# Two 4096x4096 layers as one-level Strassen products with results through DRAM, and attention by head group with its transposes on TensorE

## The diff under test

- The layers h1 and h2 are each one level of a Strassen product (the variant of Winograd) with seven block products for eight. A token half (1024) is split in two blocks of 512 tokens, inputs and outputs are split by even and odd groups of 128. For each of 16 pairs of output blocks TensorE does seven products of 16 matmuls of 128x512. VectorE makes the four weight combinations S1, S2, S3 (in place of A21) and S4 (128x2048 bf16 each), the four combinations T1 to T4 of the activations, and adds the products; ScalarE copies the first product to f32 and applies gelu.
- The seven forms of a layer's input lie in SBUF (16 x 512 columns each). The forms of the results of h1 are written to DRAM (d_frm) as they are made and loaded back over the input's forms when each has had its last use (reload). The results of h2 go to DRAM too (d_hid) and come back before w3; w3 of both halves runs after both halves of the other layers.
- Weights of h1 and h2 arrive as quarter blocks of 128x2048 into a ring of nine buffers.
- The attention is done head group by head group (16 token tiles of one group, then the next), spread over w1/w2 as well as over h1 and h2 (4 points in a step of w1/w2, 5 in a pair, 448 in all, so one unit in 7 points). The bias table is loaded once a head group, each k/v tile once. The transposes of q, k, P and the gated result are matmuls with an identity into a PSUM tile p_T, copied out by ScalarE. Buffers of most steps are single.

The diff, cut to its core:

```diff
+    STEPS = []
+    for r in range(2):
+        STEPS += [("W", r, j) for j in range(16)] + [("H", r, i) for i in range(32)]
+    first_point, n_points = [], 0
+    for (kind, _, _) in STEPS:
+        first_point.append(n_points)
+        n_points += 4 if kind == "W" else 5
+
...
+    def put(table, point, what, u):
+        table.setdefault(point, []).append((what, u))
+
+    for u in range(NU):
+        if u:
+            put(att_v, base[u], "close", u - 1)
+            put(att_t, base[u], "values", u - 1)
+            put(att_t, base[u] + 3, "gT", u - 1)
+            put(att_a, base[u] + 3, "gcopy", u - 1)
+            put(att_s, base[u] + 4, "store", u - 1)
+        put(att_v, base[u], "prod", u)
+        put(att_t, base[u], "qkT", u)
+        put(att_a, base[u], "qkcopy", u)
+        put(att_t, base[u] + 1, "scores", u)
+        put(att_v, base[u] + 1, "sums", u)
+        if u + 1 < NU:
+            put(att_s, base[u] + 2, "kvload", u + 1)
+        put(att_v, base[u] + 2, "soft", u)
+        put(att_a, base[u] + 2, "exps", u)
+        put(att_v, base[u] + 4, "weigh", u)
+        put(att_t, base[u] + 4, "PT", u)
+        put(att_a, base[u] + 4, "ptcopy", u)
+        put(att_v, base[u] + 5, "total", u)
+        if u + 2 < NU:
+            put(att_s, base[u] + 6, "load", u + 2)
...
+        def qkT(u):
+            n = u + u // 16 + 1
+            if u:
+                t.wait_ge(a_pt, u)
+                t.wait_ge(a_qk, n_qk(u))
+            t.wait_ge(q_qu[u & 1], 16 * (u // 2 + 1))
+            for c in range(2):
+                t.transpose(p_T[:, c * 128:(c + 1) * 128], s_qu[u & 1][:, c * 128:(c + 1) * 128], s_id[:, :])
+            for k, m in enumerate((n, n - 1) if u % 16 == 0 else (n,)):
+                t.wait_ge(q_kv[m & 3], 16 * (m // 4 + 1))
+                for c in range(2):
+                    c0 = 256 + k * 256 + c * 128
+                    mm = t.transpose(p_T[:, c0:c0 + 128], s_kvt[m & 3][:, c * 128:(c + 1) * 128], s_id[:, :])
+            mm.then_inc(t_tr, 1)
+
+        def gT(u):
+            t.wait_ge(v_fin, 2 * (u + 1))
+            t.wait_ge(a_pt, u + 1)
+            for c in range(2):
+                mm = t.transpose(p_T[:, 768 + c * 128:768 + (c + 1) * 128], s_gd[:, c * 128:(c + 1) * 128], s_id[:, :])
+            mm.then_inc(t_gt, 1)
+
         def scores(u):
-            i = u & 1
-            t.wait_ge(q_tr[i], 32 * (u // 2 + 1))
+            n = u + u // 16 + 1
+            t.wait_ge(a_qk, n_qk(u + 1))
             if u:
                 t.wait_ge(v_att, NV * (u - 1) + 5)
             for h in range(4):
                 r0, ch = (h % 2) * 64, h // 2
-                mm = t.matmul(p_S[:, (h % 2) * 512 + ch * 256:(h % 2) * 512 + ch * 256 + 256],
-                              qT3[i][r0:r0 + 64, ch, :], kT3[i][r0:r0 + 64, ch, :],
-                              start=True, stop=True, tile_position=(r0, 0))
+                for j in range(2):
+                    c0 = (h % 2) * 512 + ch * 256 + j * 128
+                    mm = t.matmul(p_S[:, c0:c0 + 128], qT3[r0:r0 + 64, ch, :], kT3[(n - 1 + j) & 1][r0:r0 + 64, ch, :],
+                                  start=True, stop=True, tile_position=(r0, 0))
             mm.then_inc(t_qk, 1)
 
+        def PT(u):
+            t.wait_ge(a_ex, 4 * (u + 1))
+            t.wait_ge(a_qk, n_qk(u + 1))
+            if u:
+                t.wait_ge(a_gt, u)
+            for c in range(8):
+                mm = t.transpose(p_T[:, c * 128:(c + 1) * 128], s_P[:, c * 128:(c + 1) * 128], s_id[:, :])
+            mm.then_inc(t_pt, 1)
+
         def values(u):
...
+            t.wait_ge(a_pt, u + 1)
+            if u:
+                t.wait_ge(v_fin, 2 * (u - 1) + 1)
             for h in range(4):
                 for j in range(2):
-                    mm = t.matmul(p_av[i][:, h * 64:(h + 1) * 64], PT3[i][:, 2 * h + j, :],
-                                  vb3[u % 3][:, j, h * 64:(h + 1) * 64],
+                    mm = t.matmul(p_av[:, h * 64:(h + 1) * 64], PT3[:, 2 * h + j, :],
+                                  s_kvt[(n - 1 + j) & 3][:, 256 + h * 64:256 + (h + 1) * 64],
                                   start=(h == 0 and j == 0), stop=(h == 3 and j == 1))
             mm.then_inc(t_av, 1)
...
+        def up(r, oc, w):
+            if w == 0:
+                t.wait_ge(*land_w12[r, oc])
+                if oc:
+                    t.wait_ge(a_f, 32 * r + oc)
+                elif r:
+                    t.wait_ge(a_h, a_out(31, "C11"))
+                    t.wait_ge(v_e, 5 * 31 + 4)
+            elif oc:
+                t.wait_ge(v_f, 2 * (32 * r + oc))
+            elif r:
+                t.wait_ge(v_e, 5 * 31 + 5)
+            wt = blk[b_w12[r, oc]]
+            for kc in range(8):
+                xh = blk[xh_blk[r][kc // 2]] if kc < 6 else s_stB[:, :]
+                for b in range(2):
+                    c0 = (kc & 1) * 1024 + b * 512
+                    mm = t.matmul(p_f[w][:, b * 512:(b + 1) * 512], wt[:, w * 1024 + kc * 128:w * 1024 + (kc + 1) * 128],
+                                  xh[:, c0:c0 + 512], start=(kc == 0), stop=(kc == 7))
+            mm.then_inc(t_f, 1)
+
+        def product(g, bank, what, form, start=True):
+            wt = blk[b_h[g, what]]
+            r, i = g // 32, g % 32
+            if i == 16:
+                t.wait_ge(q_F[form], 16 * (r + 1))
+            for j in range(16):
+                if i == 0 and j >= 14:
+                    if form == "B11":
+                        t.wait_ge(v_f, 2 * (32 * r + 2 * j) + 1)
+                    elif form[0] == "B":
+                        t.wait_ge(v_f, 2 * (32 * r + 2 * j + 1) + (1 if form == "B21" else 2))
+                    else:
+                        t.wait_ge(v_t, 4 * (32 * r + j) + T_AT[form])
+                if i == 16 and j == 15:
+                    if form[0] == "B":
+                        t.wait_ge(a_h, a_out(g - 1, "C" + form[1:]))
+                    else:
+                        t.wait_ge(v_t, n_t(g - 1) + T_AT[form])
+                mm = t.matmul(bank, wt[:, j * 128:(j + 1) * 128], s_F[form][:, j * 512:(j + 1) * 512],
+                              start=(start and j == 0), stop=(j == 15), skip_group_check=not start)
+            mm.then_inc(t_h, 1)
+
+        def pair(g, s):
+            r, i = g // 32, g % 32
+            X, Y = pXY[g & 1], pXY[1 - (g & 1)]
+            p0 = first_point[s]
+            attend(p0)
+            t.wait_ge(*land_h[g, "A11"])
+            if i:
+                t.wait_ge(a_h, a_out(g - 1, "C11"))
+            else:
+                t.wait_ge(a_f, 32 * (r + 1))
+            product(g, pA, "A11", "B11")
+            attend(p0 + 1)
+            t.wait_ge(v_s, 4 * g + 1)
+            if i:
+                t.wait_ge(v_e, 5 * (g - 1) + 2)
+            else:
+                t.wait_ge(v_f, 64 * (r + 1))
+            product(g, X, "S1", "T1")
+            t.wait_ge(v_s, 4 * g + 2)
+            if i:
+                t.wait_ge(v_e, 5 * (g - 1) + 4)
+            product(g, pB, "S2", "T2")
+            attend(p0 + 2)
+            t.wait_ge(v_s, 4 * g + 3)
+            if i:
+                t.wait_ge(v_e, 5 * (g - 1) + 5)
+            product(g, Y, "A21", "T3")
+            attend(p0 + 3)
+            t.wait_ge(*land_h[g, "A12"])
+            t.wait_ge(a_h, a_out(g, "P1"))
+            product(g, pA, "A12", "B21", start=False)
+            t.wait_ge(*land_h[g, "A22"])
+            t.wait_ge(v_e, 5 * g + 1)
+            product(g, pB, "A22", "T4")
+            attend(p0 + 4)
+            t.wait_ge(v_s, 4 * g + 4)
+            t.wait_ge(v_e, 5 * g + 3)
+            product(g, X, "S4", "B22", start=False)
...
+        def prod(u):
             i = u & 1
-            n0 = NV * u
             if u == 0:
                 v.wait_ge(q_bsp, 16)
                 v.wait_ge(v_init, 3 + NSP)
-
...
-            v.tensor_add(ssp3, ssp3, bsp3[:, :, 4 * g:4 * g + 4]).then_inc(v_att, 1)
+            v.tensor_add(ssp3, ssp3, bsp3[:, :, 4 * h4:4 * h4 + 4]).then_inc(v_att, 1)
             v.wait_ge(v_att, n0 + 3)
             v.tensor_add(ssp3, ssp3, mask3[:, qt, :].unsqueeze(2).broadcast_to((128, NSP, 4))).then_inc(v_att, 1)
 
-            v.wait_ge(q_tab[i], 16 * (u // 2 + 1))
-            if qt == 0:
-                v.tensor_scalar(tab3[i][:, :, 0:128], tab3[i][:, :, 0:128], s_flag[:, :], None,
-                                ALU.add).then_inc(v_fix, 1)
-                v.wait_ge(v_fix, u + 1)
...
+        def forms(n0, g11, g12, g21, g22, out):
+            v.tensor_sub(out["T1"], g12, g11).then_inc(v_t, 1)
+            v.tensor_sub(out["T3"], g22, g12).then_inc(v_t, 1)
+            v.wait_ge(v_t, n0 + 1)
+            v.tensor_sub(out["T2"], g22, out["T1"]).then_inc(v_t, 1)
+            v.wait_ge(v_t, n0 + 3)
+            v.tensor_sub(out["T4"], g21, out["T2"]).then_inc(v_t, 1)
+
...
+        def gated(r, oc):
+            v.wait_ge(t_f, tg(r, oc, 1))
+            v.wait_ge(a_f, 32 * r + oc + 1)
+            if r and oc == 0:
```

(359 more changed lines are left out.)

593 lines of the change are left out of this document (326 added, 267 removed).

## What the kernel has to compute

```python
xn = layernorm(x)
# attention branch, 16 heads of 64, 44 causal offsets (0..32, 48, 64, 96, 128, 192, ... 1536)
h = rmsnorm(xn); q, k, v = split(h @ w_qkv)
s[t, o] = q[t].k[t - o] / 8 + pos_bias[o];  a = softmax over o;  o = sum a * v[t - o]
r1 = xn + (o * sigmoid(h @ w_gate + b_gate)) @ w_out
r  = r1 + (silu(rmsnorm(r1) @ w_ffn_gate) * (rmsnorm(r1) @ w_ffn_up)) @ w_ffn_down      # 1024 -> 2816 -> 1024
# feed-forward branch, 1024 -> 4096 -> 4096 -> 4096 -> 1024
g = silu(xn @ w1.T * s1) * (xn @ w2.T * s2)
g = gelu(g @ h1.T * sh1)          # 4096 x 4096
g = gelu(g @ h2.T * sh2)          # 4096 x 4096
out = x + r + g @ w3.T * s3
```

## Baseline

| | |
|---|---|
| time, median of 3 runs | 3568.82 us (3562.24 to 3570.89) |
| the profiled execution | 3580.49 us |
| its span, slowest core | 3578.9 us (cores 3477.0 to 3578.9) |
| TensorE busy | 3355.2 us, 94% |
| VectorE busy | 1276.5 us, 36% |
| ScalarE busy | 743.5 us, 21% |
| granted TensorE clock, by core | 0.974 to 0.987 |
| DMA moved | 477.89 MB, 349610 packets, 153312 of them under 512 B |
| chain that ended last | TensorE 78%, DMA 10%, VectorE 4% |

### One profiled run, no edit

How to read it: one execution, slowest core, us unless ns; L and a number is a source line. 1 busy time by engine, 2 the same in 40 slices (tenths; PEclk the granted TensorE clock), 3 DMA queues, 4 the chain that set the end, 5 groups by cost and what they waited for, 6 DMA issues and landing times.

```text
span 3578.9 us, 40546 instructions; the slowest of 8 cores (3477.0 to 3578.9 us)
## 1 busy us (share of the span) xinstructions
PE 3355.2 (94%) x15952; PEld 1513.1 (42%) x15952; DVE 1276.5 (36%) x1517; ACT 743.5 (21%) x1201; POOL 113.8 (3%) x219
## 2 busy tenths in 40 slices
PE   2789999999997999898999898899999989999999
PEld 1334444444443444343444343344444434444444
DVE  3334111466665666562111565564000003211122
ACT  2334311222232222220011222222000001111100
POOL 0000000000000000000000000000000000000000
PEclk8899999999998999999999999999999999999999
DMA  9532363699999999998644999997445467644466
GB/s 194 143 130 82 115 115 73 116 167 184 165 184 137 182 182 173 144 176 173 126 74 77 120 178 142 154 176 131 76 77 99 78 106 177 164 79 75 76 136 183
DMA packets 349610, 477.89 MB, mean 134 GB/s; under 512 B 153312, under 2 KB 294768, under 8 KB 322032
## 3 DMA queue, kind: packets, MB, share of 16 engines
q0 software_dynamic: 30960, 223.88, 38.0%
q1 hardware_dynamic: 318464, 251.41, 32.0%
HBM read 608.88 MB, written 59.79 MB: 187 GB/s over the span
## 4 chain that ended last, share of the span: by engine, by line
PE 78%; DMA 10%; DVE 4%; SPq 4%; issue 3%; ACT 1%; DVEq 0%; ACTq 0%
PE p_f L472 69%; PE p_gm L381 6%; DMA s_PT<-s_P 4%; PE p_o L427 1%; DMA d_kv<-s_kv 1%; DMA s_kT<-d_kv 1%; DMA s_x<-x_in 1%; DVE s_xa L526 1%; DMA s_xx<-x_in 1%; DVE s_ssp L573 1%; DVE s_prod L570 1%; DMA s_ones<-ones_in 1%; SPq L964 1%; SPq L909 1%; DMA d_g<-s_gs 1%
## 5 line engine op out<-in xcount | busy, mean ns | idle before, releaser
L472 PE MATMUL p_f<-s_R,s_slab 128*128 128x512 bf16 x11264 | 2461.1, 380 | 14.6 <-DVE s_oo L670 13.3
L472 PEld LDWEIGHTS p_f<-s_R,s_slab 128*128 128x128 bf16 x11264 | 1097.6, 98 | 1344.6 <-issue 45.8
L381 PE MATMUL p_gm<-s_wm,s_xa 128*128 128x512 bf16 x1408 | 314.1, 386 | 63.5 <-ACT s_kv L732 63.0
L472 PE MATMUL p_f<-s_xn,s_slab 128*128 128x512 bf16 x1408 | 306.7, 381 | 4.9 <-ACT s_hatt L806 4.9
L784 ACT ACTIVATE s_R<-p_f,s_cst 128x1024 bf16<-128x1024 f32 x128 | 142.5, 1113 | 774.2 <-PE p_f L472 773.4
L670 DVE SCALAR_TENSOR_TENSOR s_oo<-p_f,s_cst,s_xx 128x1024 f32<-128x1024 f32 x16 | 20.6, 1285 | 659.6 <-DMA s_xx<-x_in 510.0
L381 PEld LDWEIGHTS p_gm<-s_wm,s_xa 128*128 128x128 bf16 x1408 | 138.9, 99 | 237.9 <-issue 78.4
L472 PEld LDWEIGHTS p_f<-s_xn,s_slab 128*128 128x128 bf16 x1408 | 138.3, 98 | 173.2 <-issue 8.7
L662 DVE SCALAR_TENSOR_TENSOR s_R<-p_f,s_cst,s_R 128x1024 bf16<-128x1024 f32 x64 | 82.2, 1284 | 361.8 <-PE p_f L472 361.8
L767 ACT ACT_TABLE_LOAD x64 | 82.1, 1283 | 621.1 <-DVE s_ss L598 621.1
L606 DVE TENSOR_REDUCE s_acc<-s_prod 128x256 f32<-128x1792 f32 x64 | 207.1, 3236 | 0.0
(11 more groups left out here) (71 smaller groups left out, 1129.3 us busy)
## 6 DMA issues: line engine op xcount, KB each, us to landing
s_slab<-h_in POOLq DMA_DIRECT2D x128, 1024.0 KB, 10.9
s_slab<-w_in POOLq DMA_DIRECT2D x48, 1024.0 KB, 10.0
s_ksp<-d_kv SPq DMA_DIRECT2D x192, 256.0 KB, 10.3
s_tab<-d_grep SPq DMA_DIRECT2D x64, 512.0 KB, 7.3
s_slab<-wf_in POOLq DMA_DIRECT2D x22, 1024.0 KB, 8.9
s_x<-x_in SPq DMA_DIRECT2D x7, 2048.0 KB, 14.2
d_kv<-s_kv SPq DMA_DIRECT2D x28, 512.0 KB, 2.9
s_wm<-wm_in POOLq DMA_DIRECT2D x8, 1024.0 KB, 44.3
```

What stands on the lines that cost most here:

```text
L381: mm = t.matmul(p_gm[gi & 3][:, :], xa3[p][:, kc, tt * 128:(tt + 1) * 128], wm3[2 * w + half][:, kc, :], start=(kc == 0), stop=(kc == 7))
L472: mm = t.matmul(p_f[G & 1][:, b * 512:(b + 1) * 512], w[:, w0 + kc * 128:w0 + (kc + 1) * 128], src[:, kc, c0 + b * 512:c0 + (b + 1) * 512] ...
```

## On the chip

Run time went up by 1.2%.

The changed kernel takes 3607.56 us (median; lowest run 3601.41) against 3569.85 us for the kernel before, measured again beside it: a ratio of 1.0116, 95% interval 1.0100 to 1.0132. It is slower by 1.2%. The prediction was 3505 us, faster.

A forecast was written before the change was run, and what follows sets the result against it. The prediction took TensorE to bound the kernel before where the change acts. It summed 3569 - 224 - 81 + 85 + 95 + 65 = 3509 us and predicted 3505 us, range 3410 to 3610.

The forecast's parts named there:

- 95 us of waits for results from DRAM: On TensorE: 40 us of waiting at each of two turns between the layers, and 15 us more before the last matrix.
- 224 us for 1024 matmuls fewer: Both 4096x4096 layers: seven products for eight remove 1024 of 8192 matmuls from TensorE, 224 us.
- 81 us of waits for transposing transfers removed: On TensorE: most waits for transposing transfers, 63.3 and 17.9 us, go, together 81 us.
- 85 us for transposes and scores on TensorE: Added on TensorE: about 904 transposes of 128 columns and 256 more score matmuls, at 75 ns about 85 us.
- 80 us at the two turns from the first layer to the second: Spilled results, 13.8 MB, come back from DRAM at a turn: 40 us of TensorE waiting at each of two turns.
- 15 us before w3: Before the last matrix: 15 us more of waiting for the second layer's results to come back.
- VectorE at its limit as the strongest way to be slower: In the pairs: bf16 sums at 2.3 us make VectorE need 25 us a pair, about 3630 us; slower had chance 0.25.
- 65 us of delays, 1 us a pair: Among the pairs: lumps in VectorE's work delay TensorE by perhaps 1 us a pair, 65 us.

## Looking back

### Why the prediction was wrong

It forecast 3505 us, 64 us faster, as 224 us of matmuls and 81 us of waits removed against 85 us of small matmuls, 95 us of waits for results from DRAM and 65 us of short delays (terms that add up to 3509 us). The kernel takes 3608 us and is 38 us slower. The matmuls went as forecast. The waits on TensorE did not: by the terms its idle time would grow by 79 us, and on the slowest core it grew by 155 us, from 224 to 379. The delays that come back were put too low, above all those before the transposes of the attention weights.

**Main cause.** TensorE stands still before the transposes of the attention weights P: 135 us in 40 waits in the profile after, with a lower clock behind many of them. They end a chain over two engines: TensorE makes the scores, VectorE makes the softmax input of them, ScalarE the exponentials, and TensorE transposes these. Between the points of the exponentials and of the transposes the schedule has two products of TensorE (7 us) in 26 of the 64 attention units and three in the others; 103 of the 135 us stand before those 26. At the 40 waits VectorE comes with its result 10.2 us after the scores in the mean, and ScalarE needs 5.8 us more: a table load (1.28 us), five exponentials and their sums (2.2 us by the timeline), in 27 of the 40 a second table load (1.28 us), one or two gelus (0.7 us each) or a silu (1.1 us), and the copy that frees the place in PSUM. With gelu and silu replaced by a function that needs no table load, these waits fell from 135 to 72 us and the time to 3514 us, a ratio of 0.9845 (0.9816 to 0.9874) to the kernel before against 1.0116 for the changed kernel. This one change on ScalarE turns the loss into a gain. The Trainium skill (ScalarE: Activation LUTs, What ACT_TABLE_LOAD costs) gives 1283 ns for the load; the trace agrees, at 1283 ns in each of the 64 loads before the exponentials. It adds about 1380 ns of drain for a switch; there the trace differs: 42 of the kernel's 138 loads start 0.02 us after ScalarE's operation before them, and what follows a load starts 0.01 us after its end.

Point by point:

- *224 us for 1024 matmuls fewer: right.* At full clock they start 0.216 us apart, which makes 221 us.
- *81 us of waits for transposing transfers removed: right on the slowest core alone.* It had 63.3 and 17.9 us before, and none after. But another core had 5.1 us of the first kind and spanned 3477 us, and in the mean of the eight cores the waits before the two groups of matmuls concerned were 36 us. The mean core lost 66 us.
- *85 us for transposes and scores on TensorE: about right in size.* The small matmuls went from 52 us busy to 150 us, which is 98 us more.
- *80 us at the two turns from the first layer to the second: about right, though it was to be all waiting.* Waits that name the loads are 33 us. Leaving the loads out gave 63 us (44 to 82 by the intervals); around the first turn TensorE was idle for 20 of 80 us and its granted clock was 0.88, against 1.00 without the loads.
- *15 us before w3: too low, it was 50 us.* 10 us were for the first half's results. 40 us were one wait of w3's fourth group of matmuls for VectorE's drain of the second, which needed a tile of x whose load was issued behind the second half's 8 MB and two loads of 1 MB: that issue took 59.59 us. With the 8 MB cut in four and set between the loads of x, the wait was 18 us; the time, ratio 1.0095 (1.0059 to 1.0130), does not show it beyond its interval. The sum also had nothing for the first load of q, 13.5 us.
- *VectorE at its limit as the strongest way to be slower, if sums of bf16 took the full 2.3 us: wrong.* The bf16 sums take 1.22 us for 2048 columns, against 2.28 us for the f32 pass, and VectorE is busy 316 of 440 us among the pairs, about 20 of the 27.7 us of a pair, against 20 of 26 in the prediction. The Trainium skill (VectorE: DVE Perf Modes, What auto-detection actually checks) says that an operation on two tensors of 16 bits with unit step runs in a doubled mode; the trace agrees. The outcome it was meant to cover, slower, came from the order of the chain and not from VectorE's total.
- *65 us of delays, 1 us a pair: the step that failed.* It counted VectorE's work as an average, had nothing for ScalarE, and did not lay the steps of the chain beside TensorE's products. In the profile the delay is 135 us of waits. And it was counted by pairs, while 62.5 of the 135 us lie in w1 and w2, where the sum had no delay at all. The clock comes on top: removing 63 us of these waits gave back 97 us (85 to 109 by the intervals) in the run without table loads, whose low clock was 73 us shorter in the mean of the cores; at half rate that is worth at most 36 us (an estimate).

What else was tried on this wait: with the weight sums of VectorE cut to an eighth the waits were 109 us, and 31 us came back. With the copy of the gated result ahead of the exponentials they were 66 us, and 43 us came back. With the transposes of P two points later they were gone, but only 59 us came back, since ScalarE then was late in draining w1 (56 us of waits) and in copying the transposed weights (17 us). So the wait is the visible end of a chain over VectorE and ScalarE. Of what was taken away the table loads had the larger part; that is not a division of the chain, as no run shortened VectorE's softmax part itself, which is the longer piece of it.

How the 97 us divide between shorter waits, the clock and the earlier drains is not separated by a run. That all the terms together would give the forecast is not shown either, as no run combined two of the changes.

### What to carry to other kernels

When work of another engine is spread through a stream of matmuls, lay out each dependent step with its own duration on its own engine, table loads included, and compare it with the products between the two points; an average load says nothing of this. Count them in every stretch where the work is spread, not only in the one that the change is about. TensorE paid twice for many of the waits here, once in idle time and again at half clock. Waits that only the slowest core has are a small gain for the others: look at all cores before counting them as removed, and count what is added for all.

### What the runs showed of the hardware

- After an idle time of 5.15 us TensorE ran at half its rate (0.43 us for 512 columns instead of 0.216) for about 5 us. In the stretch from 445 to 3100 us there are 33 to 35 spells of low clock by core, 211 to 236 us together, against 27 to 113 us before. Some of it falls on idle time, where it costs nothing.
- With 10 MB of loads ahead in the same queue not only the landing but the issue of a 0.5 MB load was held up: 59.59 us for the issue instruction, where those of the other fifteen loads of x took 0.4 to 5.8 us. With the 8 MB cut into pieces of 2 MB the issue behind the first piece took 0.39 us, and its transfer still 42.7 us.
- A table load on ScalarE took 1283 ns, and the next operation started 0.01 us after it; between two operations that follow each other directly it cost nothing more that the timeline shows.
- Seven loads of 1.9 MB at a turn took 30 to 43 us each in the median from issue to landing, where the 2 MB loads of x in the first stage took 14.1 us; the 80 us around the turn moved 230 GB/s at a DMA share of 0.86.
